# Start-up of an eight-core two-block attention kernel: constants by DMA, weights in three pieces, six key buffers

## Chip, cores and metric

The kernel runs on all 8 cores of one Trainium2 chip. Each core has five engines with instruction streams of their own, which meet only at semaphores: TensorE (PE; its weight loads are listed as PEld), VectorE (DVE), ScalarE (ACT), GpSimd (POOL) and SyncE (SP, which only issues DMAs). A time is the device time of the slowest core, in microseconds (us). A median of several runs is given, and besides it one execution was taken by the profiler; "span" is that execution from a core's first to its last instruction.

## Reference

1024 tokens of width 128 pass through two blocks. With 16 heads of 8 dimensions:

```python
m = silu(cond) @ ada_w + ada_b            # shift, scale, gate of attention; shift, scale, gate of the MLP
h = layer_norm(x) * (1 + scale_msa) + shift_msa
q, k, v = split(h @ qkv_w + qkv_b)        # "own": every token sees all 1024 tokens
x = x + (attend(q, k, v) @ self_o_w + self_o_b) * gate_msa
q = layer_norm(x, norm2_g, norm2_b) @ q_w + q_b
k, v = split(context @ kv_w + kv_b)       # "cross": 6404 context rows
x = x + attend(q, k, v) @ cross_o_w + cross_o_b
x = x + mlp(layer_norm(x) * (1 + scale_mlp) + shift_mlp) * gate_mlp
q = ada_norm(x; ss_q) @ Wq + bq           # "last": the normalised context once more
k, v = split(ada_norm(context; ss_kv) @ Wkv + bkv)
return x + attend(q, k, v) @ Wp + bp
```

## The kernel before

Each core owns 128 tokens and computes all keys and values for itself; nothing is exchanged between cores. There are three attentions, OWN (1024 keys), CROSS and LAST (6404 keys each), run one after the other by `attend`. Keys come in chunks of 512: two of OWN (index 0, 1), then 13 of CROSS (index 2 to 14), 13 of LAST.

**A chunk's way.** `project_keys` (PE, L919) multiplies the chunk with the key weight. ACT copies the product out twice, as fp32 (`kf`, L514) and as bf16 (first part in `kp`, L522). DVE splits the rest into a second and a third bf16 part (L720 to L722; POOL does it for chunks made beside an attention). `kp` has `STORES` = 4 buffers, taken by index; each is stored to DRAM (`own_k_parts` by SP, `cross_k_parts` by POOL's queue), and `first_part_out` waits until the store of the chunk `STORES` before it has landed. `kf` has two buffers. `project_values` (PE, L929) and `values_out` (ACT, L534) do the values.

**Keys by head.** A head pair's keys are read back (`load_pair`, L371, six loads each) into one of four ring buffers `keys`, 51 rows for each head of the pair: three rows of ones and 48 rows of key parts. Against the rows of ones stand the three bf16 parts of minus the row's maximum, so that a score comes out with its maximum taken off. The own tokens use the last 1024 columns of a ring buffer and CROSS's first 5120 keys (`CUT`) the columns before them, so those can be loaded while OWN still runs. Queries are brought to the same rows by a product with the 0/1 matrices `place` (L950).

**The start.** SP issues all loads in one order: `cols`, all tokens (`nat`), weights 0 to 14 (`w_early`), own tokens, bias rows (`wide`), `place` as fp32, the transposed context in four pieces, the other weights. POOL makes identities, zeroes `place`, then fills the whole ring with ones (`fill`, L432): the last 1024 columns first, the others after the roots of the variances and the ones of the values. ACT turns `place` into bf16 (L603). PE makes all modulations and gates (L1085 to L1088). DVE takes statistics of the two token chunks (L662 to L675), normalises them (`normalise_chunk`, L684) and then adds the biases to the modulations (L858, L859, L864). PE turns the normalised rows (L901), ACT scales them by the modulation (`h_t`, L505), and the keys of the own tokens follow.

**Order.** Each engine's stream is written out by hand in one order: own keys, own queries and values, seven chunks of CROSS (`EARLY`), then `attend(OWN)`, beside which the other six CROSS chunks are made. `attend` goes in batches of four tiles of 128 keys (L994 scores, L565 exponentials, L1010 values) with the maxima found ahead of them (L978 on PE, L755 on DVE).

## Time and profile before

| what | us |
|---|---|
| median of 3 runs | 533.36 (528.58 to 535.14) |
| the profiled execution | 526.22 |
| its span, core 3, the slowest | 524.4 |
| spans of the 8 cores | 518.5 to 524.4 |
| busy on core 3: PE, DVE, ACT, POOL | 439.1, 389.0, 304.6, 97.2 |

The profiled execution is 1.8 us longer than its span. An engine is busy while an instruction of its own runs; waiting for a semaphore is not busy. The chain of waits is followed back from the last instruction: at each step it names what released it, so a row of it is time on the path that sets the end. The timeline merges like instructions: "x8" are eight of them within the length given. The granted clock of TensorE is 1.00 at 2.4 GHz and 0.50 at 1.2 GHz.

### The profile page before, as it was taken

The page shows a single profiled execution, that of the slowest core. Times are in us where ns is not written, and L with a number is a line of the kernel's source. Part 1 is how long each engine was busy: PE and PEld are TensorE (multiplying, and loading weights), DVE is VectorE, ACT ScalarE, POOL GpSimd, SP SyncE. Part 2 cuts the span into 40 slices and gives each one's busy share as a digit, 9 for nine tenths or more (in the row PEclk, how much of TensorE's full clock was granted, in tenths as well). Part 3 has the DMA queues.
Part 4 walks back from the last instruction along what each step waited for, and adds up shares of the span by engine and source line. Part 5 has one row for each costly group of instructions (what it writes and reads, how often), then busy time and mean ns, then how long its engine had stood idle before and what let it go on. Part 6 is the DMA issues. An engine that isn't in the chain of part 4 may idle for free.

```text
span 524.4 us, 11137 instructions; the slowest of 8 cores (518.5 to 524.4 us)
## 1 busy us (share of the span) xinstructions
PE 439.1 (84%) x4526; PEld 205.3 (39%) x4526; DVE 389.0 (74%) x904; ACT 304.6 (58%) x381; POOL 97.2 (19%) x119
## 2 busy tenths in 40 slices
PE   1396599838889999999999988466999999999975
PEld 1374144313333444444444443321234444444432
DVE  4956879546877989899999850358769999999910
ACT  1375167612334767686777778221337677677685
POOL 5702055421300323122222221000000000000000
PEclk9998589866755999999999999655559999999999
DMA  7839425974100618636311003993006525600000
GB/s 232 274 89 161 132 59 130 177 167 104 60 1 20 101 48 145 122 75 121 77 52 42 31 31 65 138 142 49 2 1 95 79 43 71 96 3 1 1 2 6
DMA packets 16443, 42.57 MB, mean 81 GB/s; under 512 B 3668, under 2 KB 9816, under 8 KB 14728
## 3 DMA queue, kind: packets, MB, share of 16 engines
q1 hardware_dynamic: 14984, 36.94, 35.7%
q0 software_dynamic: 1408, 4.92, 3.8%
q8 instruction: 36, 0.59, 0.5%
q14 instruction: 15, 0.12, 0.1%
HBM read 31.16 MB, written 10.69 MB: 80 GB/s over the span
## 4 chain that ended last, share of the span: by engine, by line
PE 56%; DVE 28%; DMA 6%; issue 4%; ACT 4%; SPq 1%; POOL 0%; POOLq 0%; ACTq 0%; DVEq 0%
PE ps L1010 19%; DVE max_part L755 18%; PE ps L978 16%; PE ps L994 9%; PE ps L919 5%; DMA cross_k_parts<-kp 4%; DVE xh L684 4%; PE ps L929 3%; ACT probs L565 2%; DMA x<-in_x_own 2%; PE ps L901 1%; PE ps L1021 1%; DVE max_parts L774 1%; PE ps L950 1%; DVE max_parts L781 1%
## 5 line engine op out<-in xcount | busy, mean ns | idle before, releaser
L755 DVE TENSOR_REDUCE max_part<-ps 128x1 f32<-128x512 f32 (+2 forms) x422 | 280.2, 698 | 45.3 <-PE ps L978 41.8
L565 ACT ACTIVATE probs<-ps 128x1024 f32<-128x1024 f32 (+1 forms) x224 | 224.4, 1009 | 119.2 <-PE ps L994 116.6
L978 PE MATMUL ps<-keys,cross_queries 51*128 51x512 bf16 (+1 forms) x208 | 80.0, 422 | 11.8 <-DVE max_part L755 7.4
L978 PE MATMUL ps<-keys,last_queries 51*128 51x512 bf16 (+1 forms) x208 | 83.0, 438 | 7.5 <-DVE max_part L755 6.6
L1010 PE MATMUL ps<-probs,last_values 128*17 128x256 f32 x816 | 69.4, 408 | 2.2 <-ACT probs L565 1.5
L1010 PE MATMUL ps<-probs,cross_values 128*17 128x256 f32 x816 | 69.6, 408 | 1.6 <-ACT probs L565 1.5
L994 PE MATMUL ps<-last_queries,keys 51*128 51x128 bf16 x816 | 61.4, 228 | 0.5 <-DVE last_queries L749 0.5
L994 PE MATMUL ps<-cross_queries,keys 51*128 51x128 bf16 x816 | 61.2, 228 | 0.0
L978 PEld LDWEIGHTS ps<-keys,cross_queries 51*128 51x128 bf16 x208 | 18.6, 95 | 73.2 <-DVE max_part L755 49.8
L994 PEld LDWEIGHTS ps<-last_queries,keys 51*128 51x128 bf16 x816 | 40.6, 98 | 10.1 <-issue 7.6
L994 PEld LDWEIGHTS ps<-cross_queries,keys 51*128 51x128 bf16 x816 | 40.6, 98 | 10.0 <-issue 7.3
L978 PEld LDWEIGHTS ps<-keys,last_queries 51*128 51x128 bf16 x208 | 18.7, 96 | 64.6 <-DVE max_part L755 57.5
L447 POOL TENSOR_TENSOR rstd<-mv,minus_half 128x4 f32<-128x4 f32 (+2 forms) x19 | 17.4, 917 | 126.9 <-DVE mv L675 126.9
L465 POOL TENSOR_TENSOR kr<-kf,kp 128x512 f32<-128x512 f32 (+1 forms) x19 | 21.0, 1104 | 84.2 <-ACT kp L522 84.2
L789 DVE TENSOR_REDUCE num<-ps 128x16 f32<-128x64 f32 x24 | 4.2, 215 | 42.8 <-PE ps L1021 42.8
L684 DVE TENSOR_SCALAR xh<-nat,mv,rstd 128x128 f32<-128x128 f32 (+1 forms) x59 | 34.3, 776 | 0.1
L514 ACT ACTIVATE kf<-ps,cols 128x512 f32<-128x512 f32 (+1 forms) x28 | 18.9, 674 | 17.8 <-PE ps L919 17.6
L1010 PEld LDWEIGHTS ps<-probs,last_values 128*17 128x17 f32 x816 | 14.0, 97 | 24.5 <-issue 17.1
L1010 PEld LDWEIGHTS ps<-probs,cross_values 128*17 128x17 f32 x816 | 14.2, 97 | 23.8 <-issue 14.6
L522 ACT ACTIVATE kp<-ps,cols 128x512 bf16<-128x512 f32 (+1 forms) x28 | 18.7, 668 | 5.6 <-DMA cross_k_parts<-kp 5.6
L469 POOL TENSOR_TENSOR kp<-kr,kp 128x512 bf16<-128x512 f32 (+1 forms) x19 | 21.0, 1108 | 1.5
L978 PE MATMUL ps<-keys,own_queries 51*128 51x512 bf16 x32 | 13.8, 476 | 8.3 <-issue 6.4
(124 smaller groups left out, 409.4 us busy)
## 6 DMA issues: line engine op xcount, KB each, us to landing
keys<-last_k_parts SPq DMA_DIRECT2D x48, 200.1 KB, 8.6
keys<-cross_k_parts SPq DMA_DIRECT2D x24, 200.1 KB, 6.9
cross_k_parts<-kp POOLq DMA_DIRECT2D x12, 384.0 KB, 7.8
last_k_parts<-kp SPq DMA_DIRECT2D x12, 384.0 KB, 3.7
keys<-cross_k_parts SPq DMA_DIRECT2D x24, 160.0 KB, 10.5
nat<-in_ctx SPq DMA_DIRECT2D x12, 256.0 KB, 3.0
w<-in_w SPq DMA_DIRECT2D x2, 960.0 KB, 14.4
keys<-own_k_parts SPq DMA_DIRECT2D x48, 32.0 KB, 2.8
```

What stands on the lines that cost most here:

```text
L447: nc.gpsimd.tensor_tensor(rstd[:, slot, 0:tiles], mv[:, slot, 0:tiles, 1], minus_half[:, 0:tiles], ALU.pow).then_inc(sem("roots"), 1)
L465: nc.gpsimd.tensor_tensor(kr[:, i, r], kf[:, i, r], parts(0), ALU.subtract).then_inc(sem("pool_split"), 1)
L469: nc.gpsimd.tensor_tensor(parts(2), kr[:, i, r], parts(1), ALU.subtract).then_inc(split_done(c)[0], 1)
L514: nc.scalar.activation(kf[:, c.index % 2, 0:c.rows], ps[:, banks(c)[1], 0:c.rows], ACT.Identity, bias=KEYS[c.at.name][1])
L522: nc.scalar.activation(kp[:, c.index % STORES, SLOT_OF[0], 0:c.rows], ps[:, banks(c)[1], 0:c.rows], ACT.Identity, bias=KEYS[c.at.name][1]) ...
L565: nc.scalar.activation(probs[:, g % 2, :, 0:n, :].rearrange("p s t q -> p s (t q)"), src, ACT.Exp, scale=SCALE).then_inc(sem(f"{at.name}_e ...
L684: return nc.vector.tensor_scalar(target, source, mv[0:r, slot, t, 0:1], rstd[0:r, slot, t:t + 1], ALU.subtract, ALU.mult)
L755: nc.vector.tensor_reduce(max_part[:, p % 2, half, k:k + 1], src.rearrange("p b n -> p (b n)"), AX_X, ALU.max).then_inc(sem(f"{at.name}_ma ...
L919: nc.tensor.matmul(ps[:, banks(c)[1], 0:c.rows], KEYS[c.at.name][0], source(c)[:, 0:c.rows], start=True, stop=True).then_inc(sem("keyed"), 1)
L978: last = nc.tensor.matmul(ps[:, bank + k, 0:width], queries[at.name][rows_of(half), p, :], ring[n % SLOTS][rows_of(half), at.ring_at + c0: ...
L994: last = nc.tensor.matmul(ps[:, S_BANK + 2 * (g % 2) + half, n * P:(n + 1) * P], keys[rows_of(half), at.ring_at + t * P:at.ring_at + (t + ...
L1010: last = nc.tensor.matmul(ps[32 * n:32 * n + VW, O_BANK, 0:2 * P], values[at.name][:, t, p, :], probs[:, g % 2, :, n, :], start=(t < TILES ...
```

## The change

- `w` is loaded in three pieces: seven blocks first (`ada` 0 and 1, `qkv`, `kv`), eight later (the other `ada` blocks, `ss_q`, `ss_kv`), the rest last as before.
- PE makes the modulation of the own tokens alone from the first piece, ahead of the rows; the other three and the two gates come after the second CROSS chunk, in another PSUM bank, and DVE adds their biases after its third split. DVE makes the own modulation ahead of the normalisation, and the statistics of the own 128 tokens after it.
- The ring's rows of ones come by eight DMAs of three rows of 13 KB (`ones`), and POOL no longer fills the ring. POOL's ones behind the values wait for the last normalisation of the start.
- `place` comes as bf16 in four DMAs, and ACT no longer converts it.
- `STORES` is 6. PE runs twelve products of the identity ahead of its first wait for weights.

```diff
-STORES = 4
+STORES = 6
 EARLY = 7
+MODS_BEHIND, MODS_BANK = 1, 5
...
-WEIGHTS = [("ada", 6), ("qkv", 3), ("kv", 2), ("ss_q", 2), ("ss_kv", 2), ("q", 1), ("self_o", 1), ("cross_o", 1),
+WEIGHTS = [("ada", 2), ("qkv", 3), ("kv", 2), ("ada_more", 4), ("ss_q", 2), ("ss_kv", 2), ("q", 1), ("self_o", 1), ("cross_o", 1),
            ("mlp1", 4), ("mlp2", 4), ("last_q", 1), ("last_kv", 2), ("last_o", 1)]
...
-W_EARLY = W_AT["q"]
+W_FIRST, W_EARLY = W_AT["ada_more"], W_AT["q"]
...
-        place32 = probs[:, :, :, :, :].rearrange("p b s t q -> p (b s t q)")[:, 0:2 * PARTS * P]
...
+        def mod_weight(name, k):
+            return weight(name, k) if name != "ada" or k < 2 else weight("ada_more", k - 2)
...
-            sp.dma_start(w[:, 0:W_EARLY, :], a["w"][:, 0:W_EARLY, :]).then_inc(sem("w_early_loaded"), 16)
+            sp.dma_start(w[:, 0:W_FIRST, :], a["w"][:, 0:W_FIRST, :]).then_inc(sem("w_first_loaded"), 16)
             sp.dma_start(x[:, :], a["x_own"]).then_inc(sem("x_loaded"), 16)
-            sp.dma_start(wide[:, :, :], a["rows"].partition_broadcast(P)).then_inc(sem("wide_loaded"), 16)
-            sp.dma_start(place32, a["place"]).then_inc(sem("place_loaded"), 16)
-            for k in range(len(CTX_LOADS) - 1):
+
+            def load_ctx_t(k):
                 r = slice(CHUNK * CTX_LOADS[k], min(CHUNK * CTX_LOADS[k + 1], CTX))
                 sp.dma_start(ctx_t[:, r], a["ctx_t"][:, r]).then_inc(sem(f"ctx_t_loaded{k}"), 16)
+
+            load_ctx_t(0)
+            sp.wait_ge(sem("place_zeroed"), 1)
+            quarters = PAIRS // 2
+            for m in range(quarters):
+                quad = slice(P // quarters * m, P // quarters * (m + 1))
+                sp.dma_start(place[quad, 2 * m:2 * m + 2, :, :].rearrange("p s j r -> p (s j r)").bitcast(F32),
+                             a["place"][quad, :]).then_inc(sem("place_loaded"), 16)
+            load_ctx_t(1)
+            sp.dma_start(w[:, W_FIRST:W_EARLY, :], a["w"][:, W_FIRST:W_EARLY, :]).then_inc(sem("w_early_loaded"), 16)
+            sp.dma_start(wide[:, :, :], a["rows"].partition_broadcast(P)).then_inc(sem("wide_loaded"), 16)
+            for r in ring:
+                for half in range(2):
+                    sp.dma_start(r[HALF * half:HALF * half + PARTS, :].bitcast(F32), a["ones"]).then_inc(sem("ones_loaded"), 16)
+            for k in range(2, len(CTX_LOADS) - 1):
+                load_ctx_t(k)
...
-            sp.wait_ge(sem("token_rows"), SLOTS)
...
-            sp.wait_ge(sem("context_rows"), SLOTS)
...
             fill(place[:, :, :, :], 0.0, "place_zeroed")
-            for r in ring:
-                fill(r[:, OWN.ring_at:], TWO_ONES, "token_rows")
...
+            pool.wait_ge(sem("own_q_normed"), 1)
             ones_and_zeros(pool, OWN, 4)
             ones_and_zeros(pool, CROSS, 4)
-            for r in ring:
-                fill(r[:, 0:OWN.ring_at], TWO_ONES, "context_rows")
...
-            act.wait_ge(sem("place_zeroed"), 1)
-            act.wait_ge(sem("place_loaded"), 16)
-            quarters = PAIRS // 2
-            for m in range(quarters):
-                quad = slice(P // quarters * m, P // quarters * (m + 1))
-                last = nc.scalar.activation(place[quad, 2 * m:2 * m + 2, :, :].rearrange("p s j r -> p (s j r)"), place32[quad, :],
-                                            ACT.Copy)
-            last.then_inc(sem("place_ready"), 1)
             act.wait_ge(sem("mods_ready"), 1)
...
+            act.wait_ge(sem("mods_ready"), 3)
             attend(OWN)
...
-            dve.wait_ge(sem("x_loaded"), 16)
-            token_statistics(TOKEN["own"][0])
+            def make_mods(bank, first, end):
+
+                for k, (name, b, s) in list(enumerate(MODS))[first:end]:
+                    nc.vector.tensor_tensor(shifts[:, k:k + 1], ps[:, bank, k:k + 1], col(name, b), ALU.add)
+                    last = nc.vector.tensor_tensor(scales[:, 4 + k:5 + k], ps[:, bank, 4 + k:5 + k], col(name, s), ALU.add)
+                link(last)
+                nc.vector.tensor_scalar_add(scales[:, first:end], scales[:, 4 + first:4 + end], 1.0
+                                            ).then_inc(sem("mods_ready"), 1)
+
+            dve.wait_ge(sem("mods_product"), 1)
+            make_mods(X_BANK, 0, 1)
             for c in chunks["own"]:
                 for t in range(len(c.tiles)):
                     normalise_chunk(c, t)
+            dve.wait_ge(sem("x_loaded"), 16)
+            token_statistics(TOKEN["own"][0])
             token_normalise().then_inc(sem("own_q_normed"), 1)
-            dve.wait_ge(sem("mods_product"), 1)
-            for k, (name, b, s) in enumerate(MODS):
-                nc.vector.tensor_tensor(shifts[:, k:k + 1], ps[:, X_BANK, k:k + 1], col(name, b), ALU.add)
-                last = nc.vector.tensor_tensor(scales[:, 4 + k:5 + k], ps[:, X_BANK, 4 + k:5 + k], col(name, s), ALU.add)
-            link(last)
-            nc.vector.tensor_scalar_add(scales[:, 0:4], scales[:, 4:8], 1.0).then_inc(sem("mods_ready"), 1)
-            dve.wait_ge(sem("wide_loaded"), 16)
-            for k, (name, _) in enumerate(GATES):
-                last = nc.vector.tensor_tensor(row(name), ps[:, X_BANK, (1 + k) * P:(2 + k) * P], row(name), ALU.add)
-            last.then_inc(sem("mods_ready"), 1)
             for c in chunks["own"]:
                 split_keys(c)
             split_queries(OWN)
 
-            dve.wait_ge(sem("mods_ready"), 2)
-            make_base(OUT["own"][1], "gate_msa")
-            for c in chunks["cross"][:EARLY]:
+            for k, c in enumerate(chunks["cross"][:EARLY]):
                 split_keys(c)
+                if k == MODS_BEHIND + 1:
+                    dve.wait_ge(sem("mods_product"), 2)
+                    make_mods(MODS_BANK, 1, len(MODS))
+                    dve.wait_ge(sem("wide_loaded"), 16)
+                    for j, (name, _) in enumerate(GATES):
+                        last = nc.vector.tensor_tensor(row(name), ps[:, MODS_BANK, (1 + j) * P:(2 + j) * P], row(name), ALU.add)
+                    last.then_inc(sem("mods_ready"), 1)
+                    dve.wait_ge(sem("mods_ready"), 3)
+                    make_base(OUT["own"][1], "gate_msa")
             attend(OWN, "gate_msa")
...
-                pe.wait_ge(sem("place_ready"), 1)
+                pe.wait_ge(sem("place_loaded"), 16 * (PAIRS // 2))
...
+                    if at is OWN and p == 0:
+                        pe.wait_ge(sem("ones_loaded"), 16 * 2 * SLOTS)
...
-            pe.wait_ge(sem("w_early_loaded"), 16)
+            for _ in range(12):
+                nc.tensor.matmul(ps[:, S_BANK, 0:P], ident[:, :], ident[:, :], start=True, stop=True)
+            pe.wait_ge(sem("w_first_loaded"), 16)
             pe.wait_ge(sem("silu_ready"), 1)
-            for k, (name, b, s) in enumerate(MODS):
-                nc.tensor.matmul(ps[:, X_BANK, k:k + 1], weight(name, b), silu[:, 3:4], start=True, stop=True)
-                nc.tensor.matmul(ps[:, X_BANK, 4 + k:5 + k], weight(name, s), silu[:, 3:4], start=True, stop=True)
-            for k, (_, j) in enumerate(GATES):
-                last = nc.tensor.matmul(ps[:, X_BANK, (1 + k) * P:(2 + k) * P], silu_wide[:, :], weight("ada", j),
-                                        start=True, stop=True)
-            last.then_inc(sem("mods_product"), 1)
+
+            def mods(bank, first, end):
+                for k, (name, b, s) in list(enumerate(MODS))[first:end]:
+                    nc.tensor.matmul(ps[:, bank, k:k + 1], mod_weight(name, b), silu[:, 3:4], start=True, stop=True)
+                    last = nc.tensor.matmul(ps[:, bank, 4 + k:5 + k], mod_weight(name, s), silu[:, 3:4], start=True, stop=True)
+                return last
+
+            mods(X_BANK, 0, 1).then_inc(sem("mods_product"), 1)
             for c in chunks["own"]:
                 turn_rows(c)
             for c in chunks["own"]:
                 project_keys(c)
 
-            pe.wait_ge(sem("mods_ready"), 2)
+            pe.wait_ge(sem("mods_ready"), 1)
             token_turn(OWN)
             project_values(chunks["own"][0])
             token_queries(OWN)
@@ -1103,6 +1124,14 @@
                 project_values(c)
                 if k == 0:
                     place_rows(OWN, PLACED)
+                if k == MODS_BEHIND:
+                    pe.wait_ge(sem("w_early_loaded"), 16)
+                    mods(MODS_BANK, 1, len(MODS))
+                    for j, (_, b) in enumerate(GATES):
+                        last = nc.tensor.matmul(ps[:, MODS_BANK, (1 + j) * P:(2 + j) * P], silu_wide[:, :],
+                                                mod_weight("ada", b), start=True, stop=True)
+                    last.then_inc(sem("mods_product"), 1)
+            pe.wait_ge(sem("mods_ready"), 3)
...
-    place = np.tile(place.reshape(P // 4, -1), (4, 1))
+    place = np.tile((place.reshape(P // 4, -1) * 0x3F80).astype(np.uint16).view(np.float32), (4, 1))
+    ones = np.full((PARTS, CTX_TILES * P // 2), TWO_ONES, np.float32)
```

## Rows read from the trace of the kernel before

**Rows 1.** The chain of waits in order of time: start, length, engine, tile, line.

```profile
12.00 11.86 DVE xh L684 x8
...
24.88 0.79 ACT h_t L505
...
25.71 3.78 PE ps L919 x4
...
42.24 9.86 DMA cross_k_parts<-kp
...
54.72 2.27 DVE max_part L755 x2
...
117.44 1.88 DMA keys<-cross_k_parts
```

**Rows 2.** Line 684 alone, 0 to 30 us: ns, minimum/median/maximum.

```profile
L684 DVE TENSOR_SCALAR xh<-nat,mv,rstd x8: 329/340/10352, 11.9 to 23.5; 128x128 f32<-128x128 f32 x8
```

**Rows 3.** The timeline: start, length, engine, line, operation [idle before, and its end].

```profile
13.78 9.43 POOL L432 MEMSET keys<- 128x2752 f32 x4
...
115.63 2.14 DVE L684 TENSOR_SCALAR xh<-nat,mv,rstd 128x128 f32<-128x128 f32 x8
```

**Rows 4.** The timeline of the start: loads landing, and the first use of each.

```profile
7.27 0.87 DVE L662 BATCH_NORM_STATS2 stats<-nat 128x6 f32<-128x128 f32 x4 [2.86 <-DMA nat<-in_x_all]
...
9.98 0.17 DVE L675 TENSOR_SCALAR mv<-mv 128x4 f32<-128x4 f32 x1
...
11.13 0.56 PE L1085 MATMUL ps<-silu,w 128*128 128x1 f32 x2 [11.13 <-DMA w<-in_w]
...
13.29 3.40 ACT L603 ACTIVATE place<-probs 32x768 bf16<-32x768 f32 x4 [10.21 <-DMA probs<-in_place]
...
14.53 1.20 PE L1088 MATMUL ps<-w,silu_wide 128*128 128x128 f32 x4
...
15.53 1.06 PE L901 MATMUL ps<-ident,xh 128*128 128x128 f32 x4
```

**Rows 5.** The DMA view, 0 to 28 us: busy tenths, slices of 0.7 us.

```profile
DMA  0010915999899889999999989799988987410000
```

**Rows 6.** The timeline of SP, which issues the loads.

```profile
31.02 2.16 SPq L354 DMA_DIRECT2D own_k_parts<-kp  x2
...
35.46 12.83 SPq L371 DMA_DIRECT2D keys<-own_k_parts  x24
```

**Rows 7.** The page's DMA issues: count, KB of one, median us to landing.

```profile
keys<-own_k_parts SPq DMA_DIRECT2D x48, 32.0 KB, 2.8
```

**Rows 8.** Waits of ACT, 40 to 56 us: total us, times, longest.

```profile
ACT kp L522 <- DMA cross_k_parts<-kp: 5.6, 3, 3.0
```

**Rows 9.** The timeline of context chunks ahead of the own attention.

```profile
42.29 0.69 ACT L514 ACTIVATE kf<-ps,cols 128x512 f32<-128x512 f32 x1 [0.30 <-PE ps L919]
...
44.41 0.69 ACT L514 ACTIVATE kf<-ps,cols 128x512 f32<-128x512 f32 x1
...
45.28 0.69 DVE L722 TENSOR_TENSOR kp<-kr,kp 128x512 bf16<-128x512 f32 x1
```

**Rows 10.** The timeline of DVE: modulation and gates.

```profile
24.04 0.15 DVE L858 TENSOR_TENSOR shifts<-ps,cols 128x1 f32<-128x1 f32 x1
...
24.75 0.48 DVE L864 TENSOR_TENSOR wide<-ps,wide 128x128 f32<-128x128 f32 x2
```

**Rows 11.** Windows: stretch, length, busy PE, PEld, DVE, ACT, POOL; granted clock.

```profile
54.00:66.00 12.00, 7.50 (x37) 2.47 (x37) 9.54 (x22) 1.05 (x2) 0.76 (x1) 0.50 0.39 110
...
150.00:165.00 15.00, 13.47 (x106) 4.85 (x107) 11.41 (x26) 5.43 (x6) 1.02 (x1) 0.50 0.00 1
```

**Rows 12.** The chain of waits, two successive batches of the cross attention.

```profile
145.65 0.99 PE ps L1010 x8
...
148.56 0.99 PE ps L1010 x8
```

**Rows 13.** Windows of line 565 alone: ACT's busy us (count of batches), granted clock.

```profile
200.00:310.00 110.00, 61.67 (x63) 1.00 0.36 73
```

More of the change, by code:

```diff
@@ L1142, in keyed @@
         return m
-    w = np.concatenate([blocks(l0("ada_w")), keyed(l0("qkv_w"), 1), keyed(l0("kv_w"), 0), blocks(l1("Wss_q")),
+    ada = blocks(l0("ada_w"))
+    w = np.concatenate([ada[:, :2], keyed(l0("qkv_w"), 1), keyed(l0("kv_w"), 0), ada[:, 2:], blocks(l1("Wss_q")),
                         blocks(l1("Wss_kv")), blocks(l0("q_w")), blocks(l0("self_o_w")), blocks(l0("cross_o_w")),
@@ L1160 @@
     shared = {
-        "x_all": x.reshape(-1, P, P).transpose(1, 0, 2), "w": w, "cols": cols, "rows": rows, "place": place, "ctx_t": context.T,
+        "x_all": x.reshape(-1, P, P).transpose(1, 0, 2), "w": w, "cols": cols, "rows": rows, "place": place, "ones": ones, "ctx_t": context.T,
         "ctx": context[:whole].reshape(-1, P, P).transpose(1, 0, 2), "ctx_rest": context[whole:],
```

## The prediction

> **What bounds the kernel now.** I read the page's slices first, then the chain of waits, then the timeline of the stretches that the change touches. The chain shows three things ahead of the own attention. DVE stands in line 684 from 12.00 for 11.86 us, and the first keys follow at 25.71 [rows 1]. Line 684 alone says why: of its eight instructions the median takes 340 ns and one takes 10,352 ns [rows 2]. The timeline puts that one beside POOL's long fills, 13.78 to 23.21; the same eight take 2.14 us at 115.63, with no fill beside them [rows 3]. So the start waits on one DVE instruction that could not get on while POOL filled the ring.
>
> The second is at 42.24: 9.86 us for the store of a context chunk, on which a `kp` buffer hangs [rows 1]. ACT's waits for it sum to 5.6 us in three [rows 8]. The own attention's first maxima start at 54.72 [rows 1]. The third is at 117.44, where the cross attention starts on loads of its last keys; these follow the own attention's pace, as do the chunks made beside it. What lies behind 54.72 is therefore taken to move as one piece, and the sum is made for that moment.
>
> **The start.** The first weights are 448 KB instead of 960. The tokens were there at 7.27, 960 KB more at 11.13 [rows 4], so 448 KB take 3.86 x 448/960 = 1.80 and land at 9.1. PE's two small products take 0.9 (ten of them and the gates took 4.6, from 11.13 to 15.73 [rows 4]), to 10.0. DVE ends its statistics at 10.15 [rows 4], and one pair of modulations costs it at most the 0.7 that four took, 24.04 to 24.75 [rows 10]; I take 0.5. Four tiles at 2.14/8 = 0.27 each end at 11.75, the turn takes 1.06 [rows 4], ACT's scaling 0.79 [rows 1], hops 0.3: keys at 13.9 instead of 25.71, **11.8 earlier**. From above: PE at the higher clock halves the turn and parts of the own products behind it, 1.5 more. From below: if the first weights came no earlier than 11.13, 2 less.
>
> PE's twelve products of the identity cost nothing if they end by 9.1: at the 0.6 of one wide product (two in 1.20 [rows 4]) they take 7.2, from 2 to 9.2, under the cover of the weights' load. Without it they would cost up to 7.2. ACT's conversion, 3.40 from 13.29 [rows 4], was hidden behind the normalisation; left in place it would now delay `h_t`, so its removal is needed and gains nothing of its own. The `place` loads wait for POOL's zeros, over before 3.5; SP, with all later loads behind that wait, gets there at about the same time. POOL's ones behind the values wait for the last normalisation, near 15; behind them are the cross stores, first due after 25, and ACT's values, near 20.
>
> **The buffers.** With six, a chunk's predecessor in its buffer is six chunks back instead of four, and the sixth and seventh context chunk no longer meet a store under way. At the pitch of 2.12 (42.29 to 44.41) the split that ended at 45.97 [rows 9] would be followed by two more and end at 50.2 instead of 54.72: **4.5 earlier**. Chunks 6 and 7 by index now wait for the own chunks' stores; more on these below.
>
> **The modulations that are left** move from where DVE hid them to the row of context chunks, where PE, ACT and DVE are all full. PE: 4.6 less the pair's 0.84, 3.8 at the clock of those rows, 1.9 at twice that. DVE: three pairs 0.5, gates 0.48 [rows 10], two products for the base 0.5, some 1.5 with hops. If one hides the other it is 1.9, if they add up 5.3; I take **3.0 later**, nearer the lower end, as DVE waits for PE in the meantime.
>
> **Loads.** Until 25 us the DMA engines are all but full [rows 5]. The bytes to load stay the same to 2% (192 KB less for `place`, 313 more for the ones), so this end stays, near 25.5. The own key stores, issued at 31.02 before, with both landed by 35.46 when the pair loads start [rows 6], are now ready near 19 and queue behind the other loads. They land near 25.5 + 4.4 = 30, and the first pair's six loads (12.83/24 = 0.53 each to issue [rows 6], 2.8 to land [rows 7]) near 36. The own attention needs them at 54.72 - 11.8 - 4.5 + 3.0 = 41.4. That is hidden with 5 us to spare.
>
> The eight rows-of-ones DMAs have no like in the trace. From below they cost 313 KB of the rate above, 1.3 us. From above, if each landed alone as an own key load does, 8 x 2.8 = 22.4 [rows 7]. They are nearest to the own key loads, 24 of which were issued in 12.83 with one taking 2.8 to land: they overlap. So I take 2, within the 5 of cover.
>
> The Trainium skill (DMA: Bandwidth & Descriptors, "Why a DMA increments its semaphore by 16 and not by 1") says that a DMA goes to as many engines as divide its slowest dimension, 16 at most, so one of three rows goes to three engines, always the lowest-numbered ones. By it three engines carry eight rows of 13 KB more each; at 250 GB/s over 16 engines an estimate from that page is 6.7 us, and the own attention could start no earlier than near 41 to 43, which would take 0 to 2 us off the gain.
>
> **The clock.** From 54 to 66 PE ran at 0.50, the 1.2 GHz level, 7.50 us busy [rows 11], after standing idle in the wait for the store. That idle time goes, the wait for the first maxima stays. Between 0 and half of 7.5 I take 1.5 earlier.
>
> **Sum:** 11.8 + 4.5 - 3.0 + 1.5 = 14.8. Against the profiled execution 526.2 - 14.8 = 511.4. The median of the runs shown is 7.1 above that execution; the prediction is of a median, 533.4 - 14.8 = 518.6, taken as 518.
>
> **Rivals.**
> *Part of it comes back.* The moved products add up (5.3), the first weights come late, the clock gains nothing: 9.8 + 4.5 - 5.3 = 9.0, 524. Another way to the same: something else than the fill held line 684, say the loads, which fill the queue beside it too. For this: the loads end at 25, near the fill. Against: one instruction of ten microseconds that ends with the fill, not eight slow ones. With line 684 still slow, DVE reaches the second tile and the rest as late as before; then only the stall's 4.5 and the clock are left, 528. Within 2%. Chance 0.14.
>
> *The ones hold the queue.* At 22.4 the loads end near 47, the own stores land near 52, the first pair near 58: the own attention starts 3 later than before, 536. Against: the overlap in [rows 6, 7]. The point: as soon as the ones take over 7 us they are on the path. Within 2%. Chance 0.07.
>
> *Slower: the clock in the cross attention.* At 1.2 GHz (150 to 165, PE busy 13.47 of 15 [rows 11]) successive batches stand 2.91 apart, 145.65 to 148.56 [rows 12]; at 2.4 GHz 63 batches take 110 us, 1.75 each [rows 13]. So a batch at the low level costs 1.16 more. Nothing in the kernel sets the moment at which the level comes back. If two more head pairs, 26 batches, stay low, that is 30 us: 518 + 30 = 548. It decides beyond (14.8 + 10.7)/1.16 = 22 batches; at 13 it eats the gain. For: the cross attention will again start behind a pause of PE. Against: the batches at the low level hold the same instructions in the same order as before, and that order is not touched. Chance 0.05.
>
> **How the numbers follow.** The forecast (gain 10 to 19) has 0.74. 2% is 10.7 us, about what a measurement of this kernel can tell from no change. Forecast and its bounds: 11.8 + 1.5 + 4.5 - 1.9 + 3.7 = 19.6 at best, which is 514 from the median; runs lie 5 below the median at best, so 509 is the low end. The high end takes in the first rival, 528, and leaves out the other two and the far tails, under 0.2 together. Faster 0.76 (the forecast and a little of the first rival), same 0.18, slower 0.06.
>
> **What would show it.** Line 684 early in the trace: eight instructions near 0.34 us with none of ten, keys of the own chunks near 14. ACT without waits for `cross_k_parts` in the row of context chunks. First maxima of the own attention near 41, the first cross scores near 104.5. If the ones matter, PE waits for a DMA ahead of the first own scores, or ACT for the own stores at the fifth context chunk. If the moved products add up, DVE's splits stand over 2 us apart around the third. The prediction is wrong if the own attention starts 13 earlier and the cross attention doesn't, which would put a transfer between them, or if batches 2.9 apart go on past the first head pair of the cross attention.

## The result and the profile after

The kernel after takes 528.99 us (median of 20 runs, 524.52 to 535.97), the kernel before 531.52 in 20 runs of the same kind: a ratio of 0.9941, 95% interval 0.9915 to 0.9968. A ratio takes in only the executions in the faster of two states that the chip shows, a median all of them. The forecast was a gain of 14.8; the gain is 2.5. The profiled execution of after took 529.05, its span is 527.2 (core 5, the slowest; the others from 514.6).

The first rows to read are those of the start, and they are as forecast. The timeline of after, core 5 (columns as in [rows 3]):

```profile
1.93 5.29 PE L1101 MATMUL ps<-ident 128*128 128x128 f32 x24 [1.93 <-POOL ident L441]
...
10.98 2.13 DVE L692 TENSOR_SCALAR xh<-nat,mv,rstd 128x128 f32<-128x128 f32 x8
...
14.19 3.42 PE L935 MATMUL ps<-h_t,w 128*128 128x512 f32 x4
...
42.40 0.69 ACT L537 ACTIVATE kp<-ps,cols 128x512 bf16<-128x512 f32 x1 [9.93 <-DMA own_k_parts<-kp]
...
43.23 2.05 PE L935 MATMUL ps<-last_values,w 128*128 128x512 f32 x2 [8.85 <-ACT kp L537]
...
44.83 11.75 SPq L390 DMA_DIRECT2D keys<-own_k_parts  x24
...
53.16 1.04 PE L996 MATMUL ps<-keys,own_queries 51*128 51x512 bf16 x4 [6.17 <-DMA keys<-own_k_parts]
54.20 2.36 DVE L763 TENSOR_REDUCE max_part<-ps 128x1 f32<-128x1024 f32 x2 [4.82 <-PE ps L996]
```

Line 692 is the old line 684: eight instructions in 2.13 us, none held (11.86 in [rows 1]). The keys of the own tokens start at 14.19 instead of 25.71. That is 11.5 us won (11.4 in the mean of the eight cores), and still the first maxima of the own attention stand at 54.20 on this core, near the 54.72 of [rows 1]. What lies between is in the second half: ACT idles 9.93 us, PE behind it 8.85, both for the *own* key stores, and then PE 6.17 more for the pair loads. The chain of waits of after says the same (start, length, what):

```profile
21.30 23.45 DMA own_k_parts<-kp
...
44.83 0.32 SPq L390
...
50.26 10.33 DMA keys<-own_k_parts
...
104.57 13.85 DMA cross_k_parts<-kp
...
120.74 1.89 DMA keys<-cross_k_parts
```

The second of two stores of 384 KB hangs for 23.45 us. Before, both had landed 4.4 us after the first of them was issued [rows 6]. In the table of waits, 20 to 64 us (total, times, longest), the store that a `kp` buffer hangs on is another than in [rows 8], and the sum is about twice as long:

```profile
ACT kp L537 <- DMA own_k_parts<-kp: 10.5, 2, 9.9
...
PE ps L996 <- DMA keys<-own_k_parts: 8.9, 2, 6.2
```

The DMA view of after, 0 to 60 us (busy tenths in slices of 1.5 us; then KB of one and median us to landing):

```profile
DMA  0169998998999999999996967631002969999997
...
cross_k_parts<-kp POOLq DMA_DIRECT2D x7, 384.0 KB, 10.3
...
w<-in_w SPq DMA_DIRECT2D x1, 960.0 KB, 25.5
own_k_parts<-kp SPq DMA_DIRECT2D x2, 384.0 KB, 23.2
keys<-own_k_parts SPq DMA_DIRECT2D x24, 32.0 KB, 7.4
```

The loads no longer end near 25: the last weights, issued at 12.96, land at 38.5. And look at the slices from 37.5 to 45: 6, 3, 1, 0, 0. The own stores are still pending there, ACT and PE stand for most of it, and the share of busy engines falls to a tenth and less. A queue that is waited for while nearly all its engines idle is a sign that something in it went to few engines; the experiments test it.

Over the eight cores the first maxima start at 49.8 in the mean (46.8 to 54.2; before 52.5, 49.2 to 54.8), those of the cross attention at 116.5 (117.4). Of the 13.3 us that were forecast at the first of these moments 2.7 are there. Each is one execution, and executions of one kernel lie up to 11 us apart, so these two or three microseconds say no more than that little is left.

### The profile page after: what moved, and what is told of

Its sections match the earlier page's. It is cut to its first block, busy times and chain, and to the rows that moved or that the text cites. A ratio compares the mean times of both kernels' runs of the same rounds, so it can differ in the third digit from the quotient of the medians.

```text
span 527.2 us, 11190 instructions; the slowest of 8 cores (514.6 to 527.2 us)
## 1 busy us (share of the span) xinstructions
PE 439.7 (83%) x4550; PEld 207.6 (39%) x4550; DVE 378.7 (72%) x905; ACT 301.3 (57%) x377; POOL 86.0 (16%) x111
## 4 chain that ended last, share of the span: by engine, by line
PE 54%; DVE 25%; DMA 11%; issue 4%; ACT 3%; SPq 1%; POOL 0%; POOLq 0%; ACTq 0%; DVEq 0%
PE ps L1028 19%; DVE max_part L763 17%; PE ps L996 16%; PE ps L1012 9%; DMA own_k_parts<-kp 4%; PE ps L935 4%; DMA cross_k_parts<-kp 3%; ACT probs L580 2%; PE ps L945 2%; DMA keys<-own_k_parts 2%; PE ps L917 2%; DVE xh L692 2%; DMA w<-in_w 2%; SPq L390 1%; PE ps L1039 1%
## 5 line engine op out<-in xcount | busy, mean ns | idle before, releaser
L996 PEld LDWEIGHTS ps<-keys,cross_queries 51*128 51x128 bf16 x208 | 18.6, 95 | 75.4 <-DVE max_part L763 49.5
L462 POOL TENSOR_TENSOR rstd<-mv,minus_half 128x4 f32<-128x4 f32 (+2 forms) x19 | 17.2, 908 | 130.7 <-DVE mv L683 130.7
L537 ACT ACTIVATE kp<-ps,cols 128x512 bf16<-128x512 f32 (+1 forms) x28 | 18.7, 668 | 10.5 <-DMA own_k_parts<-kp 10.5
L692 DVE TENSOR_SCALAR xh<-nat,mv,rstd 128x128 f32<-128x128 f32 (+1 forms) x59 | 24.5, 437 | 0.1
L1028 PEld LDWEIGHTS ps<-probs,cross_values 128*17 128x17 f32 x816 | 14.2, 97 | 23.8 <-issue 14.6
L935 PE MATMUL ps<-last_values,w 128*128 128x512 f32 (+1 forms) x26 | 15.5, 682 | 8.9 <-ACT kp L537 8.8
L996 PE MATMUL ps<-keys,own_queries 51*128 51x512 bf16 x32 | 13.0, 468 | 11.8 <-DMA keys<-own_k_parts 8.9
```

The lines of the kernel that those rows point to most:

```text
L462: nc.gpsimd.tensor_tensor(rstd[:, slot, 0:tiles], mv[:, slot, 0:tiles, 1], minus_half[:, 0:tiles], ALU.pow).then_inc(sem("roots"), 1)
L537: nc.scalar.activation(kp[:, c.index % STORES, SLOT_OF[0], 0:c.rows], ps[:, banks(c)[1], 0:c.rows], ACT.Identity, bias=KEYS[c.at.name][1]) ...
L692: return nc.vector.tensor_scalar(target, source, mv[0:r, slot, t, 0:1], rstd[0:r, slot, t:t + 1], ALU.subtract, ALU.mult)
L935: nc.tensor.matmul(ps[:, banks(c)[1], 0:c.rows], KEYS[c.at.name][0], source(c)[:, 0:c.rows], start=True, stop=True).then_inc(sem("keyed"), 1)
L996: last = nc.tensor.matmul(ps[:, bank + k, 0:width], queries[at.name][rows_of(half), p, :], ring[n % SLOTS][rows_of(half), at.ring_at + c0: ...
L1028: last = nc.tensor.matmul(ps[32 * n:32 * n + VW, O_BANK, 0:2 * P], values[at.name][:, t, p, :], probs[:, g % 2, :, n, :], start=(t < TILES ...
```

## The experiments

Their times stand against the kernel before on the same chip. "Own stores landed" is the moment at which SP goes on to the pair loads, a mean over the eight cores: it is 43.3 in after.

### The rows of ones off the DMA engines

ACT writes ones over the whole ring instead, between its own first steps, and the waits for the ones are adapted; everything else is as in after.

```diff
-            for r in ring:
-                for half in range(2):
-                    sp.dma_start(r[HALF * half:HALF * half + PARTS, :].bitcast(F32), a["ones"]).then_inc(sem("ones_loaded"), 16)
...
+            for r in ring:   # on ACT
+                nc.scalar.activation(r[:, :].bitcast(F32), two_ones[:, 0:1].broadcast_to([P, CTX_TILES * P // 2]), ACT.Copy
+                                     ).then_inc(sem("ones_loaded"), 1)
```

> The changed kernel with the eight DMAs of ones taken out; ACT writes the ones over the ring in four activations in its idle time from 2.7 to 13.4 us. In the changed kernel the own key stores, issued at 19.5 and 21.3, land at 42.4 and 44.7, and the own attention's first maxima start at 54.2. Theory A, the rows of ones sit on three of the 16 DMA engines (24 rows of 13 KB, 8 each) and hold back everything that is queued behind them there: the stores land near 31 to 33, the first pair near 37, first maxima near 39 to 42, time 12 to 15 below the changed kernel, about 516. Theory B, the stores wait because they are queued behind 6.6 MB of loads, ones or not: they still land near 40, first maxima after 50, time 527 to 529. Theory C, the pair loads share the engines with the cross stores that POOL issues at that time: the stores land early, but the first pair only near 45 and first maxima near 47, time about 522.

Measured: 518.22, ratio 0.9777 (0.9724 to 0.9829). The DMA view of this kernel, 0 to 60 us, and the timeline row of its pair loads, core 4:

```profile
DMA  0498999999989999999676597969999899899200
...
w<-in_w SPq DMA_DIRECT2D x1, 960.0 KB, 18.3
own_k_parts<-kp SPq DMA_DIRECT2D x2, 384.0 KB, 8.5
```

```profile
30.73 11.85 SPq L388 DMA_DIRECT2D keys<-own_k_parts  x24
```

The own stores take 8.5 instead of 23.2 and land at 30.1 in the mean. No wait of ACT for `kp` is left. The first maxima stand at 41.5 to 42.8 on all eight cores, where the forecast had 41.4. ACT's fill is not free: it holds ACT until 14.01 and so `h_t`, and the own stores are issued at 20.2 in the mean, 1.5 later than in after. So nearly the whole missing gain hangs on eight DMAs: 12.5 us are won here of the 14.8. The clock term isn't in it. Windows of this kernel (stretch, length, busy PE, PEld, DVE, ACT, POOL, clock, DMA share, GB/s):

```profile
42.00:54.00 12.00, 6.24 (x27) 2.27 (x27) 8.89 (x21) 1.02 (x1) 0.76 (x1) 0.50 1.01 146
```

PE is at 0.50 there without having idled for a store, in the first 12 us of the own attention as before [rows 11]: nothing came earlier by it.

The same kernel once more, on another chip:

> The kernel with ACT's ones once more, unchanged, in five rounds on the same chip: 516 to 520, ratio to the kernel before 0.973 to 0.983.

Measured: 517.08 (516.35 to 519.21), 0.9776 (0.974 to 0.9811); own stores landed 30.7. This is the lowest time found, and clear of both kernels.

### The rows of ones in other shapes and numbers

One row to a DMA (24 instead of 8):

```diff
-                for half in range(2):
-                    sp.dma_start(r[HALF * half:HALF * half + PARTS, :]...
+                for n in [HALF * half + j for half in range(2) for j in range(PARTS)]:
+                    sp.dma_start(r[n:n + 1, :].bitcast(F32), a["ones"][0:1, :]).then_inc(sem("ones_loaded"), 16)
```

> The changed kernel with the ones loaded by 24 DMAs of one row of 13 KB instead of 8 of three rows, at the same place in SP's queue. Theory A (a DMA runs on as many engines as its rows allow, three here): a single row has only its columns to be cut by, 3264 = 16 x 204, so it goes to all 16 engines; the own stores land near 31 to 35 instead of 42 to 45, first maxima near 42 to 45, time 518 to 521. If instead a single row goes to one engine, all 24 rows stand on that one, the stores land after 55 and the time is over 538. Theory D (writing 13 KB into a single partition is slow, whatever engines do it): the stores land as late as in the changed kernel, near 42 to 45, time 527 to 530.

Twice as many (eight more into ring rows that nothing reads):

```diff
-                for half in range(2):
-                    sp.dma_start(r[HALF * half:HALF * half + PARTS, :]...
+                for first in (0, HALF, ROWS_USED, HALF + ROWS_USED):
+                    sp.dma_start(r[first:first + PARTS, :]...
```

> The changed kernel with twice the rows of ones: eight more DMAs of the same form into ring rows that nothing uses. Without ones the own stores land at 28.5 and 30.7, with them at 42.4 and 44.7. A: the backlog on the three engines doubles, the stores land 10 to 14 later, near 54 to 58, first maxima of the own attention near 62 to 68, time 538 to 543. B (the bytes alone, 313 KB more): 1 to 2 later, time near 530.

By POOL's queue instead of SP's, behind POOL's ones for the values:

> The changed kernel with the eight DMAs of ones issued by POOL's queue, behind its ones of the values near 16 us. A: SP's queue is free of them and ends near 26 to 31, the own stores land near 31 to 33 and first maxima stand near 39 to 43; time 515 to 520. Should POOL's queue put them on three engines too, the stores still share those engines with them: landing near 36, first maxima near 44. B: no difference to the changed kernel, 527 to 529. C: stores early, first pair late, about 522.

Measured: by row 534.47, 1.0058 (1.0017 to 1.01); twice 532.29, 1.0029 (0.9993 to 1.0066); POOL's queue 526.01, 0.9899 (0.9873 to 0.9924). The DMA view of each, 0 to 60 us, on its slowest core, in that order:

```profile
DMA  0497989997102999989999999993000023869999
...
w<-in_w SPq DMA_DIRECT2D x1, 960.0 KB, 28.2
own_k_parts<-kp SPq DMA_DIRECT2D x2, 384.0 KB, 27.2
```

```profile
DMA  0858999999998999999999999987211101479999
...
w<-in_w SPq DMA_DIRECT2D x1, 960.0 KB, 31.6
own_k_parts<-kp SPq DMA_DIRECT2D x2, 384.0 KB, 29.1
```

```profile
DMA  0189999999988999999987949320249999989810
...
w<-in_w SPq DMA_DIRECT2D x1, 960.0 KB, 26.1
...
own_k_parts<-kp SPq DMA_DIRECT2D x2, 384.0 KB, 21.6
```

With single rows the tail reads 0, 0, 0, 0 from 42 to 48 us: under a tenth of sixteen engines, about one at most, while the own stores are pending. With three rows, twice as often, it reads 2, 1, 1, 1, 0, 1 from 42 to 51, the work of a few engines. The trace also has a record of every DMA packet, without the engine's number, and the rows of ones are its packets of 13,056 bytes. Over all eight cores, after has three of them in flight for 61% of their time and more than three for 0.1%; the version by row has one for 97% of the time and hardly ever two. So a DMA of three rows goes to three engines and one of a single row to one, and what theory A had expected, that a single row is cut by its columns and goes to all 16, falls. Theory D falls too: a row alone takes 0.60 to 0.67 us, and the same bytes into the same rows land the own stores at 47.4 instead of 43.3 when they come one row to a DMA. In after the ones themselves are through by 23.9 to 27.8; what is late after that is what was queued behind them.

More rows to an engine do less than was expected, though. By row, neither the 55 nor the 538 us that were expected of one engine are reached. From the first packet to the last the ones keep their engines for 9.1 to 9.9 us in after, but only for 13.3 to 14.7 with twice as many and 15.0 to 17.2 by row. The second dose of ones moves the landing of the last weights from 39.1 to 44.8 in the mean, 5.7 us, and the own stores only from 43.3 to 47.3, where 54 to 58 had been expected; the time is 532.29 instead of 538 to 543. By then the context chunks had stopped, since ACT waited 16.3 for those very stores, and nothing else was on the engines: the first hint that the other part of the delay comes from POOL's context stores. POOL's queue helps by 2 to 3 us, with intervals of the two ratios that overlap. The own stores still land at 42.09 on the slowest core and the tail is there too; that the ones' place in SP's queue is the whole cause is refuted.

### Other places in the queues

The own stores issued on POOL's queue (the two DMAs moved from SP to POOL, ahead of the context stores):

> The changed kernel with the two own key stores issued by POOL's queue instead of SP's; the ones stay where they are. Both A and B: the stores no longer queue behind the loads and land near 26, and ACT's wait for them (10.5 us in two) goes. A: the pair loads, still on SP's queue, meet the backlog of the three engines and land no earlier than 42 to 44, first maxima near 44 to 46, time 518 to 522. B: the pair loads only wait for the end of the loads near 31 and land near 35, first maxima near 39 to 42, time about 516. C: stores early, pair loads near 45 to 50 beside the cross stores, time 522 to 526.

The ones issued by SP behind the own stores:

> The changed kernel with the eight DMAs of ones moved, unchanged in form, behind the own key stores in SP's queue. A: the stores no longer stand behind the backlog and land near 31, ACT's wait for them goes; the pair loads then meet the backlog of the ones (9 us on three engines, from 31) and the first pair lands near 41 to 45, first maxima near 42 to 47, time 518 to 523. If pair loads and cross stores share the three engines as slowly as the own stores did, first maxima near 48 to 50 and 524 to 526. B (order and bytes of the loads, not the ones): as the changed kernel, 529.

The ones in two parts, the own tokens' columns early and the other columns behind the first pair loads:

> The changed kernel with the DMAs of ones cut in two: the own tokens' columns (rows of 2 KB) at the old place, the context's columns (rows of 11 KB) behind the first four pair loads, where only the cross attention waits for them. A: the early backlog is 15% of what it was, the own stores land near 30 to 33, first maxima near 42 to 45, and the later rows are hidden; time 518 to 521. If the later rows hold back the next pair loads or the context tiles instead, 522 to 526. B: as the changed kernel, 527 to 530.

Measured: 527.92, 0.9946 (0.9922 to 0.9971); 524.65, 0.9909 (0.9868 to 0.995); 522.77, 0.982 (0.9763 to 0.9876). In the first, the stores land at 34.4 on the slowest core, not near 26 as was expected, and ACT waits 1.6; but the pair loads are still on SP's queue behind the weights (30.6 us to landing), PE waits 16.3 for them, and the time is above all three forecasts. In the second, the stores land at 31.7 in the mean and ACT's wait is gone; the pair loads now stand behind the ones, and PE waits 14.3. What is next in the queue pays. In the third most of the bytes are out of the way, and four cores start the own attention at 39.5 to 41.0, the others at 45.2 to 51.8.

### Two parts of the change alone

`STORES = 6` put into the kernel before:

> The kernel before with six key buffers instead of four and nothing else. The prediction's term: ACT's waits for cross stores (5.6 us) go, first maxima of the own attention near 50.2 instead of 54.7, time 4.5 less, 527 (ratio 0.9915). The rival, that something else ends last there (the PE clock, the pair loads, which landed long before): no change, 531.5.

POOL's fill of the context columns, in the kernel before, behind the last normalisation:

```diff
+            pool.wait_ge(sem("own_q_normed"), 1)
             for r in ring:
                 fill(r[:, 0:OWN.ring_at], TWO_ONES, "context_rows")
```

> The kernel before with one wait added: POOL's long fills of the context columns (13.8 to 23.2) wait until DVE has normalised the own tokens. Loads, weights and buffers are as before. If the fill alone held the one instruction of line 684 (10.35 us), all eight take 0.34, own keys start near 16.5 instead of 25.7. What follows depends on DVE's next instructions beside the moved fill, the splits of lines 720 to 722: if they run beside it as they do without, first maxima near 45 to 46 and the time 521 to 524; if one of them is held for the length of a fill too, the gain is gone, 529 to 532. The rival for line 684, the loads that fill the DMA engines at that time: its long instruction stays, 531.

Measured: the buffers 525.17, 0.9882 (0.9851 to 0.9914), 5.5 us for a term of 4.5, from one changed number and better than the whole change. No wait of ACT for `cross_k_parts` is left on its slowest core, and the own attention starts at 46.9 to 49.9 (49.2 to 54.8 before). The fill 524.04, 0.9842 (0.9783 to 0.99). The timeline of this last kernel, core 3:

```profile
10.69 2.67 DVE L685 TENSOR_SCALAR xh<-nat,mv,rstd 128x128 f32<-128x128 f32 x8
...
13.67 9.38 POOL L432 MEMSET keys<- 128x2752 f32 x4 [0.97 <-DVE tok_xh L685]
15.13 7.94 DVE L862 TENSOR_SCALAR scales<-scales 128x4 f32<-128x4 f32 x1
```

The loads are as before and the long instruction is gone: it was the fill. And the next small DVE instruction of that kind, four columns wide, is now the one that is held: 7.94 us, to the end of the fills at 23.05. It is held so on two of the cores (7.94 and 8.15). On the other six it takes 0.82 to 1.06, to the end of the first of the four memsets, and there the own attention starts at 43.5 to 49.7 instead of 52.9 and 53.3. The kernel before shows both kinds as well: on cores 0 to 2 line 684 is over in 7.0 us, no instruction of it longer than 3.4, and later ones of DVE are held instead; the own keys start at 23.4 to 25.8 on all eight cores all the same.

### The context stores

Five kernels ask whether POOL's context stores hold up the own stores, though they are in another queue. In the first, after with POOL waiting for both own stores ahead of its first context store:

```diff
+            for c in chunks["own"]:
+                pool.wait_ge(*stored(c))
             for c in chunks["cross"]:
```

> The changed kernel with one wait added: POOL issues no cross store before both own key stores have landed. The ones stay. In the changed kernel the last weights, which stand right ahead of the own stores in SP's queue, land at 38.5 and the own stores at 42.4 and 44.7; without ones these were near 30 and at 30.7. Theory A alone (the backlog of rows of ones on three engines): own stores still near 42 to 45, time 527 to 530 or a little later, as the cross stores now bunch. Theory C (on those engines the own stores' short packets take turns with those of the cross stores from POOL's queue, which stretches the last 2 us to 6 to 9): own stores near 36 to 39, first maxima near 46 to 49 beside the bunched cross stores, time 522 to 526.

Measured: 528.32, 0.9964 (0.9929 to 0.9999). Its DMA view, 0 to 60 us, and its waits, 20 to 64 us, core 4:

```profile
cross_k_parts<-kp POOLq DMA_DIRECT2D x7, 384.0 KB, 13.6
w<-in_w SPq DMA_DIRECT2D x1, 960.0 KB, 22.2
own_k_parts<-kp SPq DMA_DIRECT2D x2, 384.0 KB, 16.2
keys<-own_k_parts SPq DMA_DIRECT2D x24, 32.0 KB, 12.8
```

```profile
PE ps L998 <- DMA keys<-own_k_parts: 14.8, 2, 10.0
...
ACT kp L539 <- DMA cross_k_parts<-kp: 5.3, 1, 5.3
```

The own stores land at 35.4 in the mean instead of 43.3. So of the delay 7.9 us are the context stores' doing. It brings nothing, and the 522 to 526 of theory C is missed, because the context stores now come in a bunch together with the pair loads: these take 12.8, and PE waits 14.8.

In the second, ACT's fill of the version with 517.08 is cut in two, the last 2.4 us of it moved behind the own chunks, so that `h_t` isn't held:

> The kernel with ACT's ones (11.3 us in four activations, over at 14.0, which held the scaling of the own rows by some 1.3 us) with the activations cut by columns and the last one, 2.4 us, moved to ACT's pause ahead of the own attention. If the own keys are still what sets the start, first maxima move from 41.9 to near 40.6 and the time from 518.2 to 517. If the loads of the first head pair end last by now, no change.

Measured: 522.14, 0.9857 (0.9812 to 0.9902). The own stores are issued 1.5 us earlier in the mean (18.65 against 20.16, and 18.64 in after), and on five of the cores they land at 34.2 to 36.3, on the others at 27.9 to 30.1. No ones are on the DMA engines here. Three more kernels ask why: that one with POOL waiting for the own stores, the same with POOL waiting for the first pair's keys, and ACT's fill in one piece with that second wait.

> The version with ScalarE's fill in two pieces, and POOL waits for both own key stores before it issues its first context store. Theory S (the context stores share the engines with the own stores): the own stores, issued near 18.6, land near the end of the loads plus some 4, at 30 or before on every core, instead of 36.3; the pair loads then meet the bunched context stores, so the first maxima of the own attention stand at 41 to 47 and the time is 517 to 522. Theory L (the loads ahead in their own queue are late): the own stores still land at 33 or later on the slowest core, and the time is 522 or more.

> The same, but POOL waits until the first head pair's keys are loaded before it issues its first context store. Theory S: own stores by 30, the first pair's keys by 35, first maxima of the own attention at 40 to 42 on every core, at most 2 us of ScalarE's waits for a context store; 515 to 517. Theory L: own stores at 33 or later, the first pair's keys at 38 or later, first maxima past 44, and the seventh context chunk waits for its buffer besides; 521 or more.

> ScalarE's fill in one piece, and POOL waits until the first head pair's keys are loaded before its first context store. Theory S: the waits of PE for pair loads that some cores showed (3.4 to 4.8 us) go, first maxima at 41.5 to 42.5 on every core, 516 to 518, within 1 us of the version without this wait. Theory L: as without it, 517 to 519; a wait of ScalarE for a context store at the seventh chunk would take it to 520.

Measured: 523.66, 0.9867 (0.98 to 0.9935); 521.23, 0.9805 (0.9746 to 0.9864); 520.96, 0.9807 (0.9754 to 0.9859). In all 24 core records the own stores land between 27.1 and 31.2, below the 30 of theory S or little above it, and never at the 33 of theory L: theory L falls. The times that theory S promised are missed in all three, though, and so are the first maxima of the last two (39.5 to 45.3 and 41.6 to 45.8); by their times alone the first two would have spoken for theory L. In the last one the DMA view, 0 to 60 us, and the timeline of core 7 read:

```profile
DMA  0479999999798999997103379999999999998996
...
cross_k_parts<-kp POOLq DMA_DIRECT2D x7, 384.0 KB, 13.2
...
own_k_parts<-kp SPq DMA_DIRECT2D x2, 384.0 KB, 8.4
```

```profile
43.25 0.69 ACT L538 ACTIVATE kp<-ps,cols 128x512 bf16<-128x512 f32 x1 [4.04 <-DMA cross_k_parts<-kp]
```

The seventh context chunk now waits 4.04 for the first context store. The slices say why: from 28.5 to 34.5 they read 1, 0, 3, 3, as POOL sends nothing before 34.73, and from 36 on they are full. Holding the context stores back leaves engines idle first and bunches the transfers later. The plain version, in which the first context store is issued at 25.8 and the own stores end at 30, has the lowest time of the orders tried; that it is the best is not shown, since its ratio and those of the last two have intervals that overlap.

The same moment, own stores landed, orders all of this (us, mean of eight cores):

| | context stores free | held behind the own stores or the first pair |
|---|---|---|
| no rows of ones by DMA, ACT's fill in one piece | 30.1, 30.7 | 29.0 |
| no rows of ones by DMA, ACT's fill in two | 32.9 | 29.5, 29.2 |
| rows of ones by DMA (the change) | 43.3 | 35.4 |
| twice as many | 47.3 | - |

Like is compared best with the fill in two, whose own stores are issued when those of after are, at 18.6; with the fill in one piece it is 20.2. The ones then cost 35.4 - 29.4 = 6.0 us where no context store is in the way, and 43.3 - 32.9 = 10.4 where they are. (Against the fill in one piece it is 35.4 - 29.0 = 6.4 and 43.3 - 30.4 = 12.9.) The rest, 4.4 to 6.5, is neither's alone. Without the ones, the context stores add 1.4 to 3.5 (30.4 and 32.9 against 29.0 and 29.4); with them 7.9, as the ones push the own stores from a time at which the first context stores begin (issued at 25.83 and 28.98 in the version with 517.08) into one at which four of them have been issued. The packets fit this: from 30 to 40 us in after, core 5, SP's queue takes 11.6% of the time of the 16 engines, some two of them, and POOL's 65.1%.

## Why the prediction was wrong

**The start** (11.8 earlier) was right: line 692 in 2.13 us, own keys at 14.19 against 13.9, though the first weights landed at 9.9 and not 9.1. (The 4.6 us read for PE held eight small products and the two gates, not ten and the gates; a pair then takes 0.85 and not 0.9.) Its reason was right too: with the fill alone moved, the long instruction goes, while the loads stay as they were. PE's twelve products ended at 7.22, under their cover.

**The buffers** (4.5 earlier) were right: 5.5 alone. With them went a clause that the sum then priced at nothing: that chunks 6 and 7 by index wait for the own chunks' stores. That is where ACT stood 10.5 us.

**The modulations** (3.0 later) were not measured alone. With the ones off the DMA engines the first maxima of the slowest core go from 54.8 to 42.8, 12.0 earlier. The start, the buffers and this term make 13.3, and ACT's fill takes some 1.5 of it: their sum holds there. In the mean of the cores it is 10.5 (52.5 to 42.0), so it was somewhat too high.

**The clock** (1.5 earlier) wasn't there: 0.50 from 42 to 54 in the version without the stall as well.

**Loads.** "They land near 25.5 + 4.4 = 30" holds without the ones: 30.1 and 30.7. "Hidden with 5 us to spare" holds only in part: in the second run of that version PE waited 3.4 to 4.8 us for the first pair's keys on three cores.

**The rows of ones are the step that failed**: "So I take 2, within the 5 of cover". The reason given, that they are nearest to the own key loads and overlap as those do, was the fault. A pair load and a DMA of ones have nearly the same bytes (32 and 38 KB), and the row was chosen by those. What decides is how many engines the bytes lie on. The term measured 10.4 to 12.9, within its bounds of 1.3 and 22.4. Put in its place, the prediction's own arithmetic gives the result: own stores at 43.3 instead of 30, and the 6 us that it had from there to the first pair, make 49.3; the mean in after is 49.8. The slowest core loses more, 42.8 to 54.2, and the time is the slowest core's: of the 12.5 us that the version without them gains, 2.5 are left. The sentence "as soon as the ones take over 7 us they are on the path" had the mechanism, and the rival had it at 0.07.

The rule of the Trainium skill that was weighed there (DMA: Bandwidth & Descriptors, "Why a DMA increments its semaphore by 16 and not by 1") gave three engines, and 6.7 us as an estimate at the rate of the loads, some 250 GB/s (960 KB in 3.86 us [rows 4]). The trace agrees on the three engines; the ones kept them for 9.1 to 9.9 us, and with the context stores out of the way they cost the own stores 6.0 to 6.4. The conclusion drawn from it, 0 to 2 us off the gain, missed as the sum did, for the context stores were in neither.

**The context stores** are what no term had. The paragraph on loads follows SP's queue alone. POOL's queue was mentioned, "first due after 25", and not priced: there the work that had come 11.8 us earlier met a transfer that had earlier been behind it.

**Against the rivals.** "The ones hold the queue" is what happened, at 10 to 13 instead of 22.4. The clock in the cross attention cost nothing: from its first maxima to the end the slowest core took 403.4 us in after (123.8 to 527.2) and 403.9 before (120.5 to 524.4).

**What stays open.** Why 1.5 us earlier in the version with ACT's fill in two sends the own stores of five cores into the context stores and not those of the others is not shown. There, the cores whose last weights took 17.4 us or more are those that are late, 17.0 or less those that are not; what makes that difference between cores, no run told apart. How the ones and the context stores come to add 4.4 to 6.5 together is argued from the moments of issue and the shares of the queues, not shown engine by engine. Which engines the rows took from POOL's queue, and why the own stores were late there too, is open as well.

## What to carry to other kernels

Price a DMA by the engines its rows lie on, not by its bytes: a few long rows load a few engines, and every DMA behind them in the queue lands with the last of those. Here such constants did best when an engine that idled wrote them. When a change makes work ready earlier, list every queue that is busy at the new time, the other engines' too: the cover that the old time had is not the new one's. And a buffer count that frees one wait names its next: ask what the chunk `STORES` back is, and when its store lands.

## What the runs showed of the hardware

- A DVE instruction with one source in SBUF was held by POOL's memsets of 128x2752 fp32 to the end of one or several of them: 10.35 us for 128x128 [rows 2], 0.82 to 1.06 or 7.94 and 8.15 for 128x4. Subtractions with two sources took 0.69 with the fill beside them and without.
- DMAs of three rows had three packets in flight at most, but for 0.1% of the time, DMAs of one row one. From POOL's queue three rows left a thin tail like that from SP's (9, 3, 2, 0, 2 in its slices).
- POOL's context stores slow SP's own stores though they are in different queues: the same two stores of 384 KB took 8.5, 14.2, 16.2 and 23.2 us, as their neighbours were placed.
